# Masked attention: each product with the values split by halves of the queries, a half behind every two scores

**Profile.** The page is one execution under the profiler, slowest core; times in us unless marked ns, Lnnn a source line. Parts: engine busy times, 40 slices in busy tenths (PEclk is TensorE's granted clock), DMA queues, the critical chain, the costliest instruction groups (busy, mean ns, idle before and its releaser), DMA issues. The chain is left out here.

```text
span 797.9 us, 10935 instructions
## 1 busy us (share of the span) xinstructions
PE 713.7 (89%) x3872; PEld 388.7 (49%) x3872; DVE 641.1 (80%) x913; ACT 480.1 (60%) x765; POOL 262.7 (33%) x317
## 2 busy tenths in 40 slices
PE   3558999999999999999989977866999999999878
PEld 3555555555555555555434853532344444444354
DVE  5845899999989999998887977958888888888154
ACT  2946676676767676776643336520677777777730
POOL 2002766566766766565772210000402000000000
PEclk9779999999999999999999979866799999999999
DMA  8000000000000000000077169926141000000001
GB/s 225 2 28 14 14 27 15 14 26 27 28 1 28 14 22 20 14 14 14 10 273 248 49 93 125 116 56 156 37 69 13 2 2 1 2 1 1 2 9 53
DMA packets 29885, 37.16 MB, mean 47 GB/s; under 512 B 7120, under 2 KB 20480, under 8 KB 29832
## 3 DMA queue, kind: packets, MB, share of 16 engines
q1 hardware_dynamic: 27012, 35.49, 19.1%
q10 hardware_dynamic: 2820, 0.99, 0.5%
HBM read 24.90 MB, written 11.04 MB: 45 GB/s over the span
## 5 line engine op out<-in xcount | busy, mean ns | idle before, releaser
L781 POOL TENSOR_TENSOR rot_pair_sum<-rot_probs 128x256 f32<-128x256 f32 x256 | 232.9, 942 | 178.3 <-DVE rot_probs L847 178.3
L1730 DVE TENSOR_REDUCE msk_row_max<-msk_wide 128x1 f32<-128x1024 f32 x128 | 150.8, 1220 | 25.7 <-PE msk_wide L1578 25.5
L1697 ACT ACTIVATE msk_probs<-msk_ring 128x512 f32<-128x512 f32 x256 | 134.3, 604 | 33.8 <-PE msk_ring L1589 33.5
L715 ACT ACTIVATE rot_probs<-rot_scores 128x1024 f32<-128x1024 f32 x128 | 124.3, 1025 | 36.4 <-PE rot_scores L560 30.4
L574 PE MATMUL rot_acc<-rot_probs,rot_values 128*64 128x512 f32 x512 | 123.2, 602 | 0.0
L1578 PE MATMUL msk_wide<-mk_keys,mq_queries 50*128 50x512 f32 x256 | 103.8, 494 | 8.0 <-DVE msk_row_max L1730 7.9
L847 DVE TENSOR_SCALAR rot_probs<-rot_probs 128x1024 f32<-128x1024 f32 x128 | 101.0, 800 | 12.4 <-ACT rot_probs L715 12.2
L1589 PE MATMUL msk_ring<-mq_queries,mk_keys 52*128 52x512 f32 x256 | 99.0, 463 | 10.6 <-ACT msk_probs L1697 10.3
L688 ACT ACTIVATE rot_swapped<-rot_proj 32x512 f32<-32x512 f32 x128 | 72.2, 564 | 33.7 <-PE rot_proj L528 31.7
L1589 PEld LDWEIGHTS msk_ring<-mq_queries,mk_keys 52*128 52x128 f32 x256 | 43.9, 189 | 80.9 <-ACT msk_probs L1697 56.2
L1612 PE MATMUL msk_acc<-msk_probs,kept_values 128*32 128x512 f32 x512 | 69.0, 611 | 1.2
(11 more groups left out here) (269 smaller groups left out, 1124.7 us busy)
## 6 DMA issues: line engine op xcount, KB each, us to landing
mk_keys<-scratch_keys_hi SPq DMA_DIRECT2D x8, 512.0 KB
scratch_attended_t<-rot_out_t SPq DMA_DIRECT2D x14, 256.0 KB, 2.0
prep_ctx_rows<-in_ctx SPq DMA_DIRECT2D x2, 1024.0 KB, 9.8
early_ctxT_hi<-scratch_attended_t SPq DMA_DIRECT2D x1, 2048.0 KB, 10.8
scratch_keys_hi<-early_latT_hi SPq DMA_DIRECT2D x8, 256.0 KB, 2.9
scratch_keys_lo<-early_latT_lo SPq DMA_DIRECT2D x8, 256.0 KB, 3.7
mk_keys<-scratch_keys_lo SPq DMA_DIRECT2D x4, 512.0 KB
early_ctxT_lo<-scratch_attended_t SPq DMA_DIRECT2D x1, 1536.0 KB, 14.2
```

Source lines behind the costliest of these rows:

```text
L715: act.activation(probs[kt % 4][:, :], scores[kt % 2][:, :], ACT.Exp, scale=DH0 ** -0.5) \
L781: last = pool.tensor_tensor(pair_sums[PAIR_SLOT[g]][:, at], first[:, at], second[:, at], ALU.add)
L1697: act.activation(probs[(4 * unit + j) % SLOTS][:, :], ring[score_item(u, j) % BANKS][:, :], ACT.Exp) \
L1730: dve.tensor_reduce(row_max[n % 2][:, qt, h:h + 1], wide[h][:, :], AX.X, ALU.max).then_inc(s_red, 1)
```

**Starting point.**

| | before |
|---|---|
| time, median of 3 | 799.36 us (798.93 to 802.2) |
| the profiled execution's own time | 799.69 us |
| its span | 797.9 us |
| TensorE (PE) busy | 713.7 us, 89% |
| VectorE (DVE) busy | 641.1 us, 80% |
| ScalarE (ACT) busy | 480.1 us, 60% |
| in the stretch 660 to 680 us: PE / DVE / ACT busy | 18.84 / 16.23 / 15.00 us |
| granted TensorE clock in that stretch | 1.00 |

**Computes.**

```python
q = _heads(query_states @ Wq.T + bq)
k = _heads(key_states @ Wk.T + bk)
v = _heads(value_states @ Wv.T + bv)
scores = jnp.einsum('bhqd,bhkd->bhqk', q, k) / jnp.sqrt(jnp.float32(DH))
scores = scores + verse_bias + pad_bias
probs = jax.nn.softmax(scores, axis=-1)
ctx = jnp.einsum('bhqk,bhkd->bhqd', probs, v)
...
return ctx @ Wo.T + bo
```

**Patch.** The product with the values takes a half of the queries (256 of the 512) as a third argument. Half 0 comes behind a unit's first two scores and the maxima beside them, half 1 behind the other two. The waits stand ahead of half 0 and the count behind half 1. The four matmuls of a whole product are now eight, of 256 columns each. All of a section's products into `acc` are one accumulation group, which half 0 of the first unit starts and half 1 of the last one stops.

```diff
-            def attend(n, u):
+            def attend(n, u, half):
                 unit = UNITS * n + u
-                pe.wait_ge(s_exp, 4 * unit + 4)
-                if u == 0:
-                    pe.wait_ge(s_values, n + 1)
-                    if n > 0:
-                        pe.wait_ge(s_out_t, n)
+                cols = slice(half * S // 2, (half + 1) * S // 2)
+                if half == 0:
+                    pe.wait_ge(s_exp, 4 * unit + 4)
+                    if u == 0:
+                        pe.wait_ge(s_values, n + 1)
+                        if n > 0:
+                            pe.wait_ge(s_out_t, n)
                 for j in range(4):
                     h, part = 1 - j // 2, j % 2
                     at = 32 * (2 * part + h)
-                    mm = pe.matmul(acc[at:at + 32, :],
+                    mm = pe.matmul(acc[at:at + 32, cols],
                                    values[:, n, 2 * u + part, h, :, :].rearrange("p a d -> p (a d)"),
-                                   probs[(4 * unit + j) % SLOTS][:, :], start=u == 0, stop=u == UNITS - 1)
-                mm.then_inc(s_av, 1)
+                                   probs[(4 * unit + j) % SLOTS][:, cols],
+                                   start=u == 0 and half == 0, stop=u == UNITS - 1 and half == 1)
+                if half == 1:
+                    mm.then_inc(s_av, 1)
...
                     for j in range(4):
                         score(n, u, j)
                         if ahead < SECTIONS:
                             maximum(ahead, qt, j // 2, j % 2)
-                    if u > 0:
-                        attend(n, u - 1)
-                    elif n > 0:
-                        attend(n - 1, UNITS - 1)
-            attend(SECTIONS - 1, UNITS - 1)
+                        if j % 2 == 1 and u > 0:
+                            attend(n, u - 1, j // 2)
+                        elif j % 2 == 1 and n > 0:
+                            attend(n - 1, UNITS - 1, j // 2)
+            for half in range(2):
+                attend(SECTIONS - 1, UNITS - 1, half)
             turn_output(SECTIONS - 1)
```

**Predicted.** The prediction took a 2.66 us loop over TensorE and ScalarE to bound the masked stage; opening it would likeliest save 0.09 us in each of about 62 units, 5.5 us in all, giving 794 us, range 784 to 807 us.

**After the run.** New time over old: 1.020, so slower.

| | before | after |
|---|---|---|
| time, median | 800.78 us (798.93 to 802.29, 4 executions) | 818.69 us (811.78 to 829.59, 4 executions) |
| ratio to before | | 1.020, 95% interval 1.014 to 1.026 |
| the profiled execution's own time | 799.69 us | 811.78 us |
| its span | 797.9 us | 810.0 us |
| mean granted TensorE clock of the executions | 0.950 (profiled) | 0.951, 0.922, 0.931, 0.947 |

The kernel became 2% slower, where 794 us had been forecast. The ratio leaves out the highest time of the changed kernel, 829.59 us, because it lies over 1.5% above that kernel's fastest.

What follows compares the result with a forecast made beforehand.

Steps and rivals of the forecast that it cites:

- a loop over TensorE and ScalarE: Masked stage, steady units: product, next scores, exponential and freed bank set the period, 0.99 + 0.59 + 0.65 + 0.43 = 2.66 us.
- TensorE's own order: Masked stage after the change: two score pairs, waits to the product and half products limit a unit to 2.54 to 2.68 us.
- the upper end of the estimate: Half a product with the values was put at 0.50 to 0.57 us; 0.57 us gives a 2.68 us period.
- a fill that each pass pays: Product's first and second passes are whole matmuls each paying some fill, so a half costs 0.50 to 0.57 us.
- about 62 units: Masked-stage units with a product between scores: 0 to 0.13 us gained each, likeliest 0.09 us, 5.5 us in all.
- The strongest way to slower: Product's eight 107 ns weight loads unhidden: half up to 0.86 us, period 3.26 us, about 836 us; slower overall 0.22.

**Why the prediction was wrong.**

The main cause of the slowdown: in each of the 15 sections that follow another one, TensorE now comes to the first half product before ScalarE has copied the section before out of the one accumulator bank. TensorE waits 1.09 us for that copy, 16.4 us in all, and the two scores that stand behind the half product wait with it. With only each section's first product put back behind all four scores, the kernel took 792.6 us instead of 822.0 in the same comparison. With the products left as changed and only ScalarE's copy moved ahead of one exponential, it took 803.0 us; the wait was then 0.29 us.

- *What bounded the kernel: a loop over TensorE and ScalarE, in which the fourth score waited for the first exponential's bank.* Right. The 45 waits of scores, 10.3 us, vanished.
- *The new limit is TensorE's own order, 2.54 to 2.68 us for a unit of four scores and one product.* Right in kind, too high in size. It measured 2.46 us, twice 0.33 + 0.33 + 0.57. The forecast took 0.43 us from the last score to the product, from a score that had itself just waited; between running scores and the product it is 0.33 us. The half at 0.57 us was at the upper end of the estimate. The reason given for it, a fill that each pass pays, doesn't show: two halves back to back took 1.00 us against 0.99 for the whole. The extra appears only beside scores.
- *The gain holds for about 62 units, 5.5 us in all.* This step failed. It counted the first unit of a section like the others and left out a wait that stands in the diff: the section's first product must wait for the copy of `acc`. Behind four scores that wait cost nothing, but only just: the copy ended at 676.15 us and the product started at 676.29 (in the trace before). Behind two scores the product comes about 1 us too early, and ScalarE can only get to the copy after the very exponential that this unit's first score feeds. Priced by sections at full clock: 12.14 us before, 11.69 us with only the first products put back, 12.69 us with the change. So the halves gave 15 x 0.45 = 6.8 us, and the early first product took 15 x 1.00 = 15 us. That 6.8 lies close to the forecast 5.5 is in part luck: the forecast had 0.09 us in each of 62 units, and it was 0.15 us on average in the 45 that keep a product between scores without the wait.
- *The strongest way to slower: weight loads that a half can't hide, up to 0.86 us a half.* This was the wrong rival. With all products split but left at their old place the kernel took 802.2 us, a ratio of 1.0008 with an interval that holds 1, and two halves in a row took 1.00 us against 0.99 for the whole. The rival should have been the wait list that moved with half 0.
- *Not in the prediction at all: the clock at the start of the stage.* This is the second, smaller cause. There TensorE ran at a granted 0.50, 1.2 GHz. In section 0 the whole product, 1.93 us at that clock, had filled the time until VectorE's negated maxima were ready. Only half of it, 1.08 us, now stands there, the other half stands ahead of the last maxima and makes them later, and TensorE has a gap of 0.82 to 1.13 us. In the four profiles with this gap the clock rose to 2.4 GHz only between 572 and 600 us; in the four without it, between 566 and 570. With the first product of section 0 alone put back, the gap went and the time was 1.011 of the kernel before, against 1.022 for the changed kernel in another comparison. That a late clock is dear is shown within one kernel: of four executions of the changed one, one took 811.2 us at a mean clock of 0.953, and three took 821.7 to 822.8 at 0.933 to 0.938. Two profiles of it, with rises at 574 to 576 and at 598 to 600 us, differ by 10.9 us, all of it up to the second section's copy. That the gap itself holds the clock down, and not another effect of the same reordering, was not separated.

So 799.5 - 6.8 + 15 = 807.7 us at a clock that rises early, where 806.7 to 809.3 us was measured in three of four executions with section 0 put back. The eight executions of the changed kernel lie 3.5 to 22 us above that sum; the late clock accounts for most of it in the two that were profiled, and probably in the others, whose mean clock is low where their time is high. Their medians are 818.7 and 822.0 us.

The Trainium skill's page "Perfetto Trace Analysis", section "Matmuls", advises that independent matmul groups rotate through different PSUM banks, so that one group's evacuation overlaps the next group's matmuls. This case agrees: the sections share one bank, and the evacuation of 0.59 us became a 1.09 us wait as soon as the next group started earlier. The same section says that larger matmuls are more efficient than smaller ones. Back to back, 512 and 256 columns differ by no more than 0.01 us here (0.99 against 1.00 us); with scores between the halves the case agrees, 2 x 0.57 = 1.14 us against 0.99.

**What to carry to other kernels.**

When work is moved earlier in an in-order queue, move its wait list with it and price each wait at its new place, for the first and last turn of a loop too: the steady unit gained 0.20 us here, and one unit in four lost 1.1 us. A wait that costs nothing may be covered by 0.14 us only. Splitting a filler also halves what it covers, so look for a chain on another engine that it used to hide. A remedy can be another order on the engine that is waited for, which brought the kernel back to 1.003 of the time before, or an exception for the first turn, which made it 1.15% faster than before instead of 2% slower.

**What the runs showed of the hardware that was not expected.**

- Four matmuls of 256 columns into 32 output columns each, twice in a row with their own weight loads, took as long as the same four with 512 columns (1.00 and 0.99 us). The cost of a split is the changeover to other matmuls, 0.57 - 0.50 = 0.07 us a half.
- A gap of 0.82 to 1.13 us in a stretch at 1.2 GHz was followed by a late rise of the granted clock, between 572 and 600 us in four profiles against 566 to 570 us in the four without it, and at different times in executions of one kernel (574 to 576 us in one profile, 598 to 600 in the other). At 1.2 GHz a split unit took 4.32 us (576.27 - 571.95, by the starts of its first scores in the changed kernel's second profile) instead of 2.46. Once the clock was at a granted 1.00, the 15 idle times of 1.09 us, one every 12.7 us, didn't lower it: the changed kernel's profile has 1.00 in every stretch from 580 to 758 us.
- The Trainium skill's page "TensorE: Matmul & The Clock Gate", section "A second HAM failure mode: psum-queue depth-cycling", tells of a kernel in which frequent short idle times between groups of matmuls made the clock go to and fro between its two levels. No run here shows such a going to and fro in the masked stage: the clock stayed low and then rose once.
- Behind the stage's last copy the granted clock fell to 0.50 for about 3.4 us in four of the eight profiles and not at all in the other four. The four with the fall have 40.5 us of span behind the last copy, the others 39.2 to 39.3 us. What decides between them wasn't tested.
